# Norm of q and k: columns centred in the weights, squares on ScalarE, one inverse root for four token tiles

### What does this kernel compute?

```python
def _ln(z, scale=None):
    m = jnp.mean(z, axis=-1, keepdims=True)
    v = jnp.mean(jnp.square(z - m), axis=-1, keepdims=True)
    y = (z - m) * jax.lax.rsqrt(v + EPS)
    if scale is not None:
        y = y * scale
    return y
...
xn = _ln(x) * (1 + sc_msa[:, None, :]) + sh_msa[:, None, :]
qkv = xn @ w_qkv + b_qkv
qkv = qkv.reshape(B, N, 3, NH, HD).transpose(2, 0, 3, 1, 4)   # HD = 9, NH = 16
q, k, v = (qkv[0], qkv[1], qkv[2])
q = _ln(q, g_q)
k = _ln(k, g_k)
attn = jax.nn.softmax(jnp.einsum('bhqd,bhkd->bhqk', q, k) * HD ** (-0.5), axis=-1)
```

### Which lines change?

- The mean of q and k over the nine channels of a head is linear in the weights. So Pool subtracts from each row of the layer-1 weights for q and k (and of the bias) the mean over the columns of each head, once, when it prepares them. The projection then gives centred q and k.
- ScalarE, after it has copied a tile, writes the squares of its q and k from the same PSUM bank to `qk_sq`; VectorE only sums them.
- VectorE does the inverse root once per sequence, for four tiles (128x128), in place of four times 128x32.
- Pool multiplies q and k by the inverse root, and then q alone by the product of both scale vectors.
- The stage `qkv` has one more slot, without banks; splitting and turning of tiles come one slot later, in all layers.

```diff
-BANKS_OF = {"prep": (), "mods": (2,), "norm": (0, 2, 0), "qkv": (2, 2, 2, 2, 2, 2), "proj": (2,), "gate": (1, 0),
+BANKS_OF = {"prep": (), "mods": (2,), "norm": (0, 2, 0), "qkv": (2, 2, 0, 2, 2, 2, 2), "proj": (2,), "gate": (1, 0),
             "mlp": (7, 0), "rotate": (2,)}
-ROOM = {"prep": (), "mods": (1,), "norm": (4, 1, 2), "qkv": (2, 2, 2, 2, 2, 2), "proj": (2,), "gate": (2, 1),
+ROOM = {"prep": (), "mods": (1,), "norm": (4, 1, 2), "qkv": (2, 2, 1, 2, 2, 2, 2), "proj": (2,), "gate": (2, 1),
         "mlp": (1, 1), "rotate": (1,)}
...
-            if st[0] == "qkv" and slot >= 2:
+            if st[0] == "qkv" and slot >= 3:
...
-        nwt = sb("nwt", [P, 2, 32])
+        nwt = sb("nwt", [P, 2, T])
...
-        qk_sq = sb("qk_sq", [P, 2 * NH, HD])
-        qk_mean = sb("qk_mean", [P, 2 * NH])
-        qk_var = sb("qk_var", [P, 2 * NH])
-        qk_rstd = sb("qk_rstd", [P, 2 * NH])
+        qk_both = sb("qk_both", [P, HD])
+        qk_sq = sb("qk_sq", [P, 2, 2 * NH, HD])
+        w_mean = sb("w_mean", [P, 2 * NH])
+        qk_var = sb("qk_var", [P, T, 2 * NH])
+        qk_rstd = sb("qk_rstd", [P, T, 2 * NH])
+        qk_tmp = sb("qk_tmp", [P, T, 2 * NH])
...
+            def centre(w, mean):
+
+                heads = w.rearrange("p (h d) -> p h d", d=HD)
+                link(pool.tensor_tensor(mean, heads[:, :, 0], heads[:, :, 1], ALU.add))
+                for d in range(2, HD):
+                    link(pool.tensor_tensor(mean, mean, heads[:, :, d], ALU.add))
+                link(pool.tensor_scalar(mean, mean, 1.0 / HD, None, ALU.mult))
+                link(pool.tensor_tensor(heads, heads, mean.unsqueeze(2).to_broadcast([mean.shape[0], 2 * NH, HD]),
+                                        ALU.subtract))
+
+            def normed(t):
+
+                qk = qkv_tok[:, t, 0:2 * C].rearrange("p (h d) -> p h d", d=HD)
+                if t == 0:
+                    pool.wait_ge(s["qk_scaled"], seen.next("qk_scaled"))
+                link(pool.tensor_tensor(qk, qk, qk_rstd[:, t, :].unsqueeze(2).to_broadcast([P, 2 * NH, HD]), ALU.mult))
+                pool.tensor_tensor(qk[:, 0:NH, :], qk[:, 0:NH, :],
+                                   qk_both[:, :].unsqueeze(1).to_broadcast([P, NH, HD]), ALU.mult)\
+                    .then_inc(s["qk_normed"], 1)
+                pool.wait_ge(s["qk_normed"], seen.next("qk_normed"))
...
                 pool.wait_ge(item_in, staged[i])
+                if i == LAYER_ITEM[1]:
+                    centre(raw_a[:, 0:2 * C], w_mean[:, :])
+                    centre(raw_d[:, 0:2 * C], w_mean[0:DW, :])
                 link(pool.tensor_copy(hi[:, 0:na], raw_a[:, 0:na]))
                 pool.tensor_tensor(lo[:, 0:na], raw_a[:, 0:na], hi[:, 0:na].bitcast(F32), ALU.subtract)\
                     .then_inc(s["pool_done"], 1)
...
-                for slot in range(2 + T):
-                    ring.take(), ring.take()
-                    if 1 <= slot <= T:
-                        t = slot - 1
+                if blk == B:
+                    pool.wait_ge(gain_in, 32)
+                    link(pool.tensor_tensor(qk_both[:, :], qk_gain[:, 0, :], qk_gain[:, 1, :], ALU.mult))
+                for slot, banks in enumerate(BANKS_OF["qkv"]):
+                    for _ in range(banks):
+                        ring.take()
+                    if blk // B == 1 and slot == 2:
+                        normed(0)
+                    if blk // B == 1 and 2 <= slot <= T:
+                        normed(slot - 1)
+                    if 2 <= slot < 2 + T:
+                        t = slot - 2
                         heads = lambda at: qkv_tok[:, t, at:at + C].rearrange("p (h d) -> p h d", d=HD)
                         pool.wait_ge(s["hi_ready"], 3 * seen.next("hi_ready"))
...
+                for slot, banks in enumerate(BANKS_OF["qkv"]):
+                    taken = [ring.take() for _ in range(banks)]
                     if slot < 2:
                         copied += [(drained, before + 1) for _, drained, before in taken]
                         for i, (bk, drained, _) in enumerate(taken):
                             act.wait_ge(s["qkv_full"], seen.next("qkv_full"))
-                            act.activation(qkv_tok[:, 2 * slot + i, :], bk[:, 0:3 * C], ACT.Copy).then_inc(drained, 1)
-                    if 1 <= slot <= T:
-                        t = slot - 1
+                            copy = act.activation(qkv_tok[:, 2 * slot + i, :], bk[:, 0:3 * C], ACT.Copy)
+                            if blk // B == 1:
+                                copy.then_inc(s["qk_copied"], 1)
+                                act.wait_ge(s["qk_copied"], seen.next("qk_copied"))
+                                if seen.n["qk_copied"] > 2:
+                                    act.wait_ge(s["qk_squared"], seen.n["qk_copied"] - 2)
+                                act.activation(qk_sq[:, i, :, :],
+                                               bk[:, 0:2 * C].rearrange("p (h d) -> p h d", d=HD), ACT.Square)\
+                                    .then_inc(drained, 1)
+                            else:
+                                copy.then_inc(drained, 1)
+                    if 2 <= slot < 2 + T:
+                        t = slot - 2
...
-                    if slot >= 2:
+                    if slot >= 3:
...
-            def rsqrt(y, v, t):
+            def rsqrt(y, v, t, signal=None):
 
                 link(dve.tensor_scalar(y.bitcast(I32), v.bitcast(I32), -0.5, 1597463007.0, ALU.mult, ALU.add))
-                for _ in range(3):
+                for i in range(3):
                     link(dve.scalar_tensor_tensor(out=t, in0=v, scalar=-0.5, in1=y, op0=ALU.mult, op1=ALU.mult))
                     link(dve.tensor_tensor(t, t, y, ALU.mult))
-                    link(dve.scalar_tensor_tensor(out=y, in0=t, scalar=1.5, in1=y, op0=ALU.add, op1=ALU.mult))
+                    ins = dve.scalar_tensor_tensor(out=y, in0=t, scalar=1.5, in1=y, op0=ALU.add, op1=ALU.mult)
+                    if i == 2 and signal is not None:
+                        ins.then_inc(signal, 1)
+                    else:
+                        link(ins)
...
+                for slot, banks in enumerate(BANKS_OF["qkv"]):
+                    taken = [ring.take() for _ in range(banks)]
                     if slot < 2:
                         copied += [(drained, before + 1) for _, drained, before in taken]
-                    if slot < T and l == 1:
-                        t = slot
-                        if blk == B and t == 0:
-                            dve.wait_ge(gain_in, 32)
-                        dve.wait_ge(*copied[t])
-                        qk = qkv_tok[:, t, 0:2 * C].rearrange("p (h d) -> p h d", d=HD)
-                        wide = lambda v: v.unsqueeze(2).to_broadcast([P, 2 * NH, HD])
-                        dve.tensor_reduce(qk_mean[:, :], qk, AX.X, ALU.add).then_inc(s["dve_done"], 1)
-                        done[0] += 1
-                        fill[0]()
-                        dve.wait_ge(s["dve_done"], done[0])
-                        link(dve.tensor_scalar(qk_mean[:, :], qk_mean[:, :], 1.0 / HD, None, ALU.mult))
-                        link(dve.tensor_tensor(qk, qk, wide(qk_mean[:, :]), ALU.subtract))
-                        link(dve.tensor_tensor(qk_sq[:, :, :], qk, qk, ALU.mult))
-                        link(dve.tensor_reduce(qk_var[:, :], qk_sq[:, :, :], AX.X, ALU.add))
-                        link(dve.tensor_scalar(qk_var[:, :], qk_var[:, :], 1.0 / HD, EPS, ALU.mult, ALU.add))
-                        rsqrt(qk_rstd[:, :], qk_var[:, :], nwt[:, 0, :])
-                        link(dve.tensor_tensor(qk, qk, wide(qk_rstd[:, :]), ALU.mult))
-                        g4 = qkv_tok[:, t, 0:2 * C].rearrange("p (w h d) -> p w h d", w=2, d=HD)
-                        dve.tensor_tensor(g4, g4, qk_gain[:, :, :].unsqueeze(2).to_broadcast([P, 2, NH, HD]),
-                                          ALU.mult).then_inc(s["qk_normed"], 1)
-                        dve.wait_ge(s["qk_normed"], seen.next("qk_normed"))
+                    if slot < 2 and l == 1:
+                        for i in range(2):
+                            t = 2 * slot + i
+                            dve.wait_ge(*copied[t])
+                            dve.tensor_reduce(qk_var[:, t, :], qk_sq[:, i, :, :], AX.X, ALU.add)\
+                                .then_inc(s["qk_squared"], 1)
+                            dve.wait_ge(s["qk_squared"], seen.next("qk_squared"))
+                            fill[0]()
+                    if slot == 1 and l == 1:
+                        link(dve.tensor_scalar(qk_var[:, :, :], qk_var[:, :, :], 1.0 / HD, EPS, ALU.mult, ALU.add))
+                        rsqrt(qk_rstd[:, :, :], qk_var[:, :, :], qk_tmp[:, :, :], s["qk_scaled"])
+                        dve.wait_ge(s["qk_scaled"], seen.next("qk_scaled"))
                     yield
...
-                for slot in range(2 + T):
+                for slot in range(3 + T):
```

(18 more changed lines are left out.)

### Where does the old version spend its time?

How to read it: one execution, slowest core, us unless ns; L and a number is a source line. 1 busy time by engine, 2 the same in 40 slices (tenths; PEclk the granted TensorE clock), 3 DMA queues, 4 the chain that set the end, 5 groups by cost and what they waited for, 6 DMA issues and landing times.

```text
span 945.4 us, 11211 instructions
## 1 busy us (share of the span) xinstructions
PE 764.5 (81%) x3571; PEld 443.5 (47%) x3571; DVE 601.7 (64%) x1770; ACT 381.3 (40%) x682; POOL 167.5 (18%) x352
## 2 busy tenths in 40 slices
PE   5697989878997699788757987979886879979746
PEld 1353544346654344456443444535443545446335
DVE  3367887773238957842578677477788477784332
ACT  0221564433533344344333432416443446646511
POOL 5401021321111100213321002121003021021020
PEclk9999999987997568889975786779998999999957
DMA  3210101010120000011100000010000100000000
GB/s 85 67 34 6 37 8 41 18 40 1 46 64 21 1 23 11 12 32 49 47 18 1 23 12 1 12 32 0 24 12 12 32 1 24 12 12 1 13 1 12
DMA packets 22716, 21.24 MB, mean 22 GB/s; under 512 B 4832, under 2 KB 17016, under 8 KB 22659
## 3 DMA queue, kind: packets, MB, share of 16 engines
q1 hardware_dynamic: 22610, 20.52, 8.3%
q10 hardware_dynamic: 48, 0.02, 0.0%
HBM read 13.62 MB, written 0.61 MB: 15 GB/s over the span
## 4 chain that ended last, share of the span: by engine, by line
PE 57%; DVE 33%; issue 5%; ACT 3%; POOL 1%; DMA 0%; SPq 0%; DVEq 0%; ACTq 0%; POOLq 0%
PE m_bank L1362 10%; DVE row_max L911 10%; PE o_bank L1384 8%; PE s_bank L1345 7%; PE d_bank L1499 7%; PE m_bank L1551 3%; PE d_bank L1445 2%; PE m_bank L1371 2%; PE d_bank L1490 2%; DVE h_tok L970 2%; DVE gram_rows L1152 2%; PE d_bank L1493 1%; PE d_bank L1491 1%; PE d_bank L1492 1%; PE d_bank L1402 1%
## 5 line engine op out<-in xcount | busy, mean ns | idle before, releaser
L752 ACT ACTIVATE probs<-s_bank 128x512 f32<-128x512 f32 x384 | 222.8, 598 | 394.9 <-PE s_bank L1345 391.8
L911 DVE TENSOR_REDUCE row_max<-m_bank 128x1 fp32r<-128x512 f32 x384 | 255.6, 686 | 125.2 <-PE m_bank L1362 119.4
L1362 PE MATMUL m_bank<-k_pad,q_t 128*128 128x512 f32 x348 | 178.5, 527 | 47.4 <-DVE row_max L911 14.1
L1345 PE MATMUL s_bank<-q_t,k_pad 128*128 128x512 f32 x384 | 175.7, 461 | 2.6 <-ACT probs L752 1.6
L1362 PEld LDWEIGHTS m_bank<-k_pad,q_t 128*128 128x128 f32 x348 | 73.7, 216 | 123.4 <-issue 38.1
L1384 PE MATMUL o_bank<-probs,v_aug 128*32 128x512 f32 x768 | 119.7, 700 | 4.1 <-DVE o_tok L929 3.3
L1345 PEld LDWEIGHTS s_bank<-q_t,k_pad 128*128 128x128 f32 x384 | 83.3, 217 | 23.2 <-ACT probs L752 11.0
L1499 PE MATMUL d_bank<-w,g_act 128*128 128x144 f32 (+1 forms) x480 | 61.8, 287 | 8.7 <-issue 8.7
L1499 PEld LDWEIGHTS d_bank<-w,g_act 128*128 128x128 f32 (+1 forms) x480 | 59.5, 190 | 14.6 <-ACT g_act L821 13.1
L674 POOL TENSOR_TENSOR h_tok<-h_tok,mod 128x144 f32<-128x144 f32 x48 | 24.3, 507 | 220.4 <-DVE h_tok L970 220.4
L1551 PE MATMUL m_bank<-gram_rows,ident 64*64 64x208 f32 (+42 forms) x128 | 41.7, 415 | 4.8 <-DVE gram_rows L1152 4.2
(11 more groups left out here) (239 smaller groups left out, 1178.3 us busy)
## 6 DMA issues: line engine op xcount, KB each, us to landing
k_pad<-k_t SPq DMA_DIRECT2D x96, 64.0 KB, 2.0
raw_a<-in_L_cond_w_dram SPq DMA_DIRECT2D x10, 288.0 KB
w<-in_L_cond_w_dram SPq DMA_DIRECT2D x10, 288.0 KB
w_rows<-in_L_cond_W_dram SPq DMA_DIRECT2D x8, 141.8 KB
raw_d<-in_L_cond_w_dram SPq DMA_DIRECT2D x30, 36.0 KB
x_tok<-in_x_dram SPq DMA_DIRECT2D x2, 288.0 KB, 4.0
w<-in_L_cond_W_fc_dram SPq DMA_DIRECT2D x2, 288.0 KB
raw_a<-in_L_cond_W_fc_dram SPq DMA_DIRECT2D x2, 288.0 KB
```

Of the source, the lines that this page charges most:

```text
L752: act.activation(probs[:, n % PROBS, :], s_banks[n % S_BANKS][:, :], ACT.Exp, scale=HD ** -0.5)\
L911: dve.tensor_reduce(row_max[:, grp % 2, t, MAXROW + 32 * j:MAXROW + 32 * j + 1], bk[:, :], AX.X, ALU.max).then_inc(drained, 1)
L1345: pe.matmul(s_banks[n % S_BANKS][:, :], k_pad[:, grp % PADS, j, kt * P:(kt + 1) * P], q_t[:, par, g, :], start=True, stop=True).then_inc(s ...
L1362: ins = pe.matmul(bk[:, :], q_t[:, par, g, t * P:(t + 1) * P], k_pad[:, grp % PADS, j, :], start=True, stop=True)
```

### What were the times without the change?

| what | value |
|---|---|
| median of 3 runs | 943.3 us (941.29 to 946.74) |
| the profiled execution's own time | 947.13 us |
| its span in the trace | 945.4 us |
| TensorE (PE) busy | 764.5 us, 81% |
| its weight loads (PEld) busy | 443.5 us, 47% |
| VectorE (DVE) busy | 601.7 us, 64% |
| ScalarE (ACT) busy | 381.3 us, 40% |
| Pool busy | 167.5 us, 18% |
| granted TensorE clock, mean | 0.872 |

### Faster or slower?

The kernel now needs 2.7% less time.

The changed kernel took 926.5 us, the median of 4 executions (917.05 to 940.69), against 944.0 us before (941.29 to 946.74). The ratio is 0.9733, with a 95% interval of 0.9684 to 0.9781: about 25 us less. Four more executions took 918.17 to 938.07 us, beside 940.30 to 948.46 us for the kernel before, and gave 0.9765 (0.9689 to 0.9840). The ratios leave out the four of these eight executions that took over 930 us (mean granted clock 0.842 to 0.870, against 0.859 to 0.906 in the other four). The median of all eight is 930.6 us. The profile taken first is of an execution of 940.69 us, so a second one, of 918.17 us, stands beside it.

What follows compares the result with a forecast made beforehand. The prediction took VectorE to bound the two norm stretches of layer 1, with TensorE next. VectorE loses 30 us, of which 14 come back (7 per stretch), from 944.0 us to 929 us, range 920 to 939.

Steps and rivals of the forecast that it cites:

- VectorE's sum: Norm of q and k, layer 1: VectorE's 40 us for eight tiles become 6.4 us, so VectorE loses 30 us.
- The gain of 14 us, 7 in each stretch: Two norm stretches of layer 1: of VectorE's 15 us less in each, 7 us come back, as TensorE is next.
- The extra slot costs nothing that I can name: Stage `qkv`: the added slot without banks shifts other side work by about a step, at no cost it could name.
- the feared loss: ScalarE behind Pool's products while exponentials wait, shifted vector chains on the row maxima: eats 14 us, 950 us; slower 0.03.

### Why the forecast had the bound right and the size wrong

**The main cause.** The change took about 31 us of VectorE work out of two stretches of the span, one per sequence of layer 1 (attention steps 96 to 112 and 160 to 176, 47 and 49 us before), in which VectorE, in program order, was the bound. TensorE took over most of the path there. In a profiled execution of 918.17 us its idle time in the stretches fell by 9.4 us, and its busy time for the same matmuls by 11.6 us, at a higher granted clock. With 34 us of VectorE work whose result nobody uses put into the changed kernel, it took 960.3 us instead of 917 to 941. With the old norm kept on VectorE but no engine waiting for its result in the stretches, the kernel took 946.6 us against 942.4. So it was VectorE's time, and not the waits of ScalarE for the norm, which the trace before shows as 29 us in eight waits. Which of the works that stood behind the norm on VectorE mattered, the row maxima or the solver's steps, was not tried apart.

**VectorE's sum: right.** The forecast took 40 us for the old norm and 10 us for the new, with 0.29 us for an operation on 128x128. Measured: 0.292 us; 31 to 32 us gone from VectorE's 601.7 us. The Trainium skill, in "VectorE: DVE Perf Modes", section on the TRN2 errata, gives (N+151)/0.96 ns for a two-input fp32 addition, measured there at N of 512 and 2048. An estimate by that page is 191, 291 and 457 ns for N of 32, 128 and 288. The traces agree, with 192, 292 and 458 ns for multiplications of these sizes; two groups of 128x288 took longer, 478 and 489 ns on average. The cost that does not grow with the tile is what one root for four tiles saves.

**The gain of 14 us, 7 in each stretch: wrong.** The step that failed is TensorE's own time in a stretch. The forecast took its 22.6 and 21.1 us, in windows of 32 and 30 us, as a fixed floor, counted as gain only the time in which TensorE was idle, and put the clock at nothing, though it named it. But TensorE's time was a time at a low clock. Over the same 141 and 158 matmuls TensorE was busy 36.3 and 36.8 us before, at a granted clock of 0.67 and 0.70, and 30.7 and 30.8 us in the execution of 918.17 us, at 0.79 and 0.87. That is 11.6 us. Steps 112 to 128, just behind the first stretch, gave 4.0 us more, with their time at 1.2 GHz down from 14.1 to 3.4 us, and steps 192 to 216, which hold nothing of the change, another 4.8 us. The idle time, the only term of the forecast, gave 9.4 us instead of 14.

In the execution of 940.69 us the idle time fell by much the same, 9.9 us, but TensorE's busy time rose by 4.0 us, at 0.67 and 0.64. The stretches shrank by 5.9 and 0.0 us. That the first comes near 7 us, and that the median of all eight executions, 930.6 us, comes near the forecast's 929, is luck: a term too large and one left out.

Why the clock rose is shown only in part. In the four profiles with 36 to 43 us of VectorE work per stretch it lies between 0.58 and 0.70, in the three with 22 to 27 us between 0.64 and 0.87, and without the norm, at 17 and 19 us, it is 0.97 and 0.91; there the first stretch takes 26.7 us instead of 47.2. So it goes with VectorE's load, but the first two ranges overlap. The Trainium skill, in "TensorE: Matmul & The Clock Gate", section on HAM oscillation, says of a kernel that waits for DMA that the waits between bursts of matmuls make the clock fall to its lower level and that the next burst then starts slow. The two ends of this ordering agree, with TensorE busy 77% of the first stretch before and 96% without the norm. It does not settle why one and the same kernel was granted 0.87 in one execution and 0.64 in another, with TensorE busy for 78% and 83% of the second stretch (30.84 of 39.6 us and 40.75 of 49.0 us). The cause of that stays open.

**"The extra slot costs nothing that I can name": wrong.** With the schedule of the change and the old norm, the kernel took 963.5 us against 944.9. The turning matmuls started 30.2 us into the second stretch instead of 19.1 us, and TensorE had 17.7 us of work behind VectorE's chain instead of 10.5. Steps 256 to 272 took 27.6 to 27.9 us in all six profiles with the extra slot, and 22.9 and 23.2 us in the two without it; in the changed kernel the steps up to 320 give 4 to 6 us back. What the slot costs in the changed kernel's stretches was not tried.

**Pool and ScalarE: right, the feared loss did not come.** Pool's products take 0.68 and 0.47 us per tile, and ScalarE waits for them once per sequence, 8.4 us in two waits instead of 29.0 in eight. The centring runs on Pool once, between 174.8 and 182.5 us of the span, and steps 0 to 96 took 215.4 us against 215.9. No execution reached the feared 950 us. Still, what is left of the norm costs something: without any of it, on the same schedule, the kernel took 916.1 us, and the stretches were 15.6 us shorter. Whether Pool is the better place for the products stays open: with both on VectorE the kernel took 928.5 us, ratio 0.9824 (0.9782 to 0.9866), and the changed kernel had 0.9733 (0.9684 to 0.9781) and 0.9765 (0.9689 to 0.9840). How the gain divides among centring, squares, batched root and products was not measured part by part.

### What carries over to other kernels?

Where an engine that works in program order is busy for most of a stretch, its time there can be the price, even if another engine's waits for its result look like the cost. Two tests tell these apart: the same work written aside, and work that nobody needs put back. The floor that the next engine sets must not be read from its busy time in the slow stretch: if that engine is TensorE, the granted clock of the stretch has to stand beside it, and the floor is a range. Here the same matmuls gave 11.6 us back in one execution and took 4.0 us more in another. The changed kernel spread from 917 to 941 us in eight executions, and the kernel before from 938 to 954 in 24. So more executions, and profiles of more than one of them, are needed to size such a gain.

### What was not expected of the hardware?

- The same 141 matmuls, in the same order, took 36.4 us busy at a granted clock of 0.67 and 25.6 us at 0.97; a group of eight turning matmuls took 1.94 us or 0.84 us within one stretch, 12 us apart.
- The busier stretch did not get the higher clock: over the same 158 matmuls one kernel was granted 0.64 in an execution with TensorE busy for 83% of the stretch, and 0.87 in one with 78%.
- A stretch without any edit (steps 192 to 216) took 70.3 us at 0.76 in two profiles of two kernels and 65.5 us at 0.90 in a third.
- One slot more between two stages, with no instruction added, cost 1.65% (0.97 to 2.32) while VectorE was the bound.
